# Heads innermost in the position sums and in a second buffer of queries

**Trace summary.** The page is one execution under the profiler, slowest core; times in us unless marked ns, Lnnn a source line. Parts: engine busy times, 40 slices in busy tenths (PEclk is TensorE's granted clock), DMA queues, the critical chain, the costliest instruction groups (busy, mean ns, idle before and its releaser), DMA issues.

```text
span 528.8 us, 11868 instructions
## 1 busy us (share of the span) xinstructions
PE 493.6 (93%) x4448; PEld 465.3 (88%) x4448; DVE 368.9 (70%) x956; ACT 341.3 (65%) x926; POOL 186.8 (35%) x177
## 2 busy tenths in 40 slices
PE   5986898999999999999999999999999888799997
PEld 4985797999999999999999999999988777799996
DVE  5456648877887888788868887878688798732220
ACT  3536687777677858775876678677866767444431
POOL 3816533731643163226313531453236452000000
PEclk9997999999999999999999999999999899799999
DMA  8743021004001200220021002100212100000000
GB/s 219 122 78 97 1 33 30 2 1 61 1 2 16 47 1 2 31 31 2 2 32 30 2 2 33 30 1 2 34 29 68 39 2 1 1 16 16 31 30 30
DMA packets 14163, 15.98 MB, mean 30 GB/s; under 512 B 7582, under 2 KB 11877, under 8 KB 13893
## 3 DMA queue, kind: packets, MB, share of 16 engines
q1 hardware_dynamic: 13842, 14.80, 14.3%
q10 hardware_dynamic: 264, 0.43, 0.3%
HBM read 7.36 MB, written 2.36 MB: 18 GB/s over the span
## 4 chain that ended last, share of the span: by engine, by line
PE 77%; DVE 11%; ACT 4%; issue 3%; POOL 2%; DMA 2%; ACTq 1%; SPq 0%; DVEq 0%; POOLq 0%
PE bank L1001 20%; PE bank L1056 11%; PE bank L1030 8%; PE bank L1020 7%; PE bank L1186 6%; PE bank L1127 6%; PE bank L1050 5%; PE bank L1043 4%; PE bank L1045 3%; PE bank L1044 3%; DVE OT L642 3%; DVE negmax L840 2%; DVE PT_lo L175 2%; ACT P L676 2%; PE bank L976 2%
## 5 line engine op out<-in xcount | busy, mean ns | idle before, releaser
L516 POOL TENSOR_TENSOR P<-P,rden 128x512 f32<-128x512 f32 x96 | 98.9, 1042 | 227.7 <-DVE rden L845 227.7
L676 ACT ACTIVATE P<-bank,negmax 128x256 f32<-128x256 f32 x192 | 89.3, 471 | 11.4 <-DVE negmax L840 10.2
L685 ACT ACTIVATE PT_hi<-bank 128x512 fp32r<-128x512 f32 x96 | 57.5, 599 | 57.3 <-PE bank L1030 57.1
L642 DVE TENSOR_TENSOR OT<-bank,OT 64x225 f32<-64x225 f32 (+2 forms) x224 | 84.7, 378 | 5.4 <-PE bank L1050 0.6
L1030 PE MATMUL bank<-ident,P 128*128 128x128 f32 x384 | 61.8, 284 | 12.2 <-DVE PT_lo L175 9.8
L175 DVE TENSOR_TENSOR PT_lo<-bank,PT_hi 128x512 fp32r<-128x512 f32 x96 | 65.4, 681 | 10.7 <-ACT PT_hi L685 10.3
L840 DVE TENSOR_REDUCE negmax<-bank 128x2 f32<-128x512 f32 x96 | 61.6, 683 | 16.0 <-PE bank L1020 15.9
L1043 PE MATMUL bank<-PT_hi,V_hi 128*128 128x256 f32 x192 | 61.6, 321 | 2.1 <-ACT OT L694 0.7
L1030 PEld LDWEIGHTS bank<-ident,P 128*128 128x128 f32 x384 | 41.9, 142 | 23.0 <-issue 11.1
L1056 PE MATMUL bank<-q_hi,key_hi 128*34 128x90 f32 (+3 forms) x272 | 60.3, 249 | 0.6 <-DVE k_lo L601 0.6
L1056 PE MATMUL bank<-q_lo,key_hi 128*34 128x90 f32 (+3 forms) x272 | 60.8, 250 | 0.0
(11 more groups left out here) (110 smaller groups left out, 1243.4 us busy)
## 6 DMA issues: line engine op xcount, KB each, us to landing
rel_whole<-rel_stage SPq DMA_DIRECT2D x32, 96.0 KB, 3.4
rel_whole<-rel_stage SPq DMA_DIRECT2D x28, 90.0 KB, 2.9
out<-OT SPq DMA_DIRECT2D x8, 192.0 KB, 2.0
raw_sb<-in_qkw SPq DMA_DIRECT2D x3, 384.0 KB, 8.3
raw_sb<-in_qkw SPq DMA_DIRECT2D x6, 192.0 KB, 8.2
val_raw<-in_val_rel SPq DMA_DIRECT2D x3, 264.0 KB, 5.7
pw_sb<-in_proj_w SPq DMA_DIRECT2D x1, 576.0 KB, 4.9
rel_whole<-in_w SPq DMA_DIRECT2D x1, 576.0 KB, 4.3
```

Of the source, the lines that this page charges most:

```text
L516: pool.tensor_tensor(P[h % 3][:], P[h % 3][:], rden[:, h % 4, :].unsqueeze(2).to_broadcast([128, TC, S]), ALU.mult).then_inc(probs_scaled, 1)
L642: ins = eng.tensor_tensor(dst, src, dst, ALU.add)
L676: ins = act.activation(P[h % 3][:, t, :], score_bank[h % 2][:, t * S:t * S + S], ACT.Exp, bias=negmax[:, h % 4, t:t + 1], accum_out=den[:, ...
```

**Starting point.**

| | before |
|---|---|
| median of the timed runs | 529.8 us |
| the profiled execution's own time | 530.75 us |
| its span | 528.8 us |
| mean granted clock of TensorE | 0.984 |
| TensorE busy (matmuls) | 493.6 us, 93% |
| VectorE busy | 368.9 us, 70% |
| ScalarE busy | 341.3 us, 65% |
| GpSimd busy | 186.8 us, 35% |
| chain that ended last: TensorE / VectorE / ScalarE / GpSimd | 77% / 11% / 4% / 2% |

**Task.**

```python
attn = jnp.einsum('bhqd,bhkd->bhqk', q, k) * scale
r_p_k = tab_kv[iv] + tab_kh[ih]
attn = attn + jnp.einsum('bhqd,qkd->bhqk', q, r_p_k) * scale
attn = jax.nn.softmax(attn, axis=-1)
out = jnp.einsum('bhqk,bhkd->bhqd', attn, v)
r_p_v = tab_vv[iv] + tab_vh[ih]
out = out + jnp.einsum('bhqk,qkd->bhqd', attn, r_p_v)
h = tok(x); h = h + attn_block(layernorm(h)); h = h + ffn(layernorm(h))
```

**Modification.** WT is laid out as [partition, token, head]. The queries are evacuated into new buffers near_hi and near_lo, also [partition, token, head pair], single instead of double; the relative keys read these. GpSimd copies them into q_hi and q_lo, [partition, head pair, token], also single now, which the scores read. The copies of the next batch come after heads 3, 7 and 10, and the three stages of placing the relative scores move from after heads 9, 10, 11 to after 8, 9, 11.

```diff
+COPY_Q, PLACE_REL = (3, 7, 10), (8, 9, 11)
+def by_head(t):
+    return t[:].rearrange("p s r -> p r s")
+def by_token(t):
+    return t.rearrange("p r s -> p s r")
...
-        q_hi[1] = sb("q_hi1", [128, PAIRS, S], F32R)
-        q_lo[1] = sb("q_lo1", [128, PAIRS, S], F32R)
-        WT = [sb(f"WT{f}", [3 * REL, HALF, S], F32R) for f in range(2)]
+        q_hi = sb("q_hi", [128, PAIRS, S], F32R)
+        q_lo = sb("q_lo", [128, PAIRS, S], F32R)
+        WT = [by_head(sb(f"WT{f}", [3 * REL, S, HALF], F32R)) for f in range(2)]
...
-        q_hi[0] = sb("q_hi0", [128, PAIRS, S], F32R)
-        q_lo[0] = sb("q_lo0", [128, PAIRS, S], F32R)
+        near_hi = by_head(sb("near_hi", [128, S, PAIRS], F32R))
+        near_lo = by_head(sb("near_lo", [128, S, PAIRS], F32R))
...
+            def copy_q(b, j):
+                pool.wait_ge(moved["q"], b.at(TILES["q"], j + 1))
+                wait(pool, scores_ready, b.at(H, 4 * j + 4 - H))
+                pairs = slice(2 * j, 2 * j + 2)
+                for near, q in ((near_hi, q_hi), (near_lo, q_lo)):
+                    pool.tensor_copy(q[:, pairs, :], near[:, pairs, :]).then_inc(q_copied, 1)
...
-                    if h >= H - THIRDS and b.exists(1):
-                        place_rel(b.after(1), h - (H - THIRDS))
+                    if h in COPY_Q and b.exists(1):
+                        copy_q(b.after(1), COPY_Q.index(h))
+                    if h in PLACE_REL and b.exists(1):
+                        place_rel(b.after(1), PLACE_REL.index(h))
...
-            if j == 0 and kind == "q" and on_act:
-                wait(eng, scores_ready, b.at(H, -H))
+            if kind == "q" and on_act:
+                wait(eng, q_copied, b.at(2 * TILES["q"], 2 * (j + 1 - TILES["q"])))
...
-                        copy(hi[:, pairs, :], whole, SCALE).then_inc(moved_hi["q"], 1)
+                        copy(by_token(hi[:, pairs, :]), by_token(whole), SCALE).then_inc(moved_hi["q"], 1)
...
-                    ins = eng.scalar_tensor_tensor(out=lo[:, pairs, :], in0=whole, scalar=SCALE,
-                                                   in1=hi[:, pairs, :].bitcast(F32), op0=ALU.mult, op1=ALU.subtract)
+                    ins = eng.scalar_tensor_tensor(out=by_token(lo[:, pairs, :]), in0=by_token(whole),
+                                                   scalar=SCALE, in1=by_token(hi[:, pairs, :]).bitcast(F32), op0=ALU.mult, op1=ALU.subtract)
...
+                    pe_.wait_ge(q_copied, b.at(2 * TILES["q"], 2 * (r // 2) + 2))
...
-                terms = ((key_hi, q_hi), (key_hi, q_lo), (key_lo, q_hi))
+                terms = ((key_hi, near_hi), (key_hi, near_lo), (key_lo, near_hi))
```

More of the change, by code:

```diff
@@ L243, in build @@
             gT = [late.enter_context(nc.sbuf_tensor(f"gT{p}", [128, PAIRS, S], F32)) for p in range(2)]
-        q_hi, q_lo = [None] * 2, [None] * 2
-        q_hi[1] = sb("q_hi1", [128, PAIRS, S], F32R)
-        q_lo[1] = sb("q_lo1", [128, PAIRS, S], F32R)
-        WT = [sb(f"WT{f}", [3 * REL, HALF, S], F32R) for f in range(2)]
+        q_hi = sb("q_hi", [128, PAIRS, S], F32R)
+        q_lo = sb("q_lo", [128, PAIRS, S], F32R)
+        WT = [by_head(sb(f"WT{f}", [3 * REL, S, HALF], F32R)) for f in range(2)]
         OT = [sb(f"OT{p}", [128, PAIRS, S]) for p in range(2)]
@@ L318, in build @@
         low_set = sem("low_set")
+        q_copied = sem("q_copied")
         rel_hi_ready = sem("rel_hi_ready")
@@ L503, in add_bias @@
                                    ALU.add).then_inc(bias_added, 1)
+            for j in range(TILES["q"]):
+                copy_q(Batch(0), j)
             pool.wait_ge(hot_placed, 2 * TC)
@@ L584, in evacuate @@
                 pairs = slice(2 * j, 2 * j + 2)
-                hi, lo = (q_hi[p], q_lo[p]) if kind == "q" else (k_hi, k_lo)
+                hi, lo = (near_hi, near_lo) if kind == "q" else (k_hi, k_lo)
                 whole = G[:, :].rearrange("p (r s) -> p r s", r=2)
@@ L1011, in scores @@
                     pe_.wait_ge(rel_ready, b.at(THIRDS, r // 2 + 1))
+                    pe_.wait_ge(q_copied, b.at(2 * TILES["q"], 2 * (r // 2) + 2))
                 wait(pe_, probs_ready, b.at(H, 2 * r))
-                p = b.par
                 for t in range(TC):
                     queries, where = slice(t * 128, t * 128 + 128), slice(t * S, t * S + S)
-                    terms = ((q_hi[p][:, r, queries], k_hi[:, r, :]), (q_lo[p][:, r, queries], k_hi[:, r, :]),
-                             (q_hi[p][:, r, queries], k_lo[:, r, :]), (rel[:, r, queries], key_hot_sb[:]))
+                    terms = ((q_hi[:, r, queries], k_hi[:, r, :]), (q_lo[:, r, queries], k_hi[:, r, :]),
+                             (q_hi[:, r, queries], k_lo[:, r, :]), (rel[:, r, queries], key_hot_sb[:]))
                     for n, (q, k) in enumerate(terms):
@@ L1052, in rel_keys @@
             def rel_keys(out_t, b, cols, queries):
-                terms = ((key_hi, q_hi), (key_hi, q_lo), (key_lo, q_hi))
+                terms = ((key_hi, near_hi), (key_hi, near_lo), (key_lo, near_hi))
                 for n, (key, q) in enumerate(terms):
-                    ins = mm(out_t, key[:, cols], queries(q[b.par]), start=(n == 0), stop=(n == len(terms) - 1))
+                    ins = mm(out_t, key[:, cols], queries(q), start=(n == 0), stop=(n == len(terms) - 1))
                 return ins
```

**After the run.** Slower: a run takes 2.6% more time than it did.

The kernel became slower: 543.48 us (median of four, 542.65 to 545.49) against 529.88 us before (528.55 to 530.93) beside it. The ratio is 1.0264, 95% interval 1.0227 to 1.0300.

A forecast was written before the change was run, and what follows sets the result against it. The prediction took TensorE to bound the middle of the kernel: 5.4 us a batch, 43 us over 8 batches, less 16 us for costs, gave 27 us gained and 503 us, range 489 to 519.

The forecast's parts named there:

- Weighing the other engines by how full they would be: Middle of the kernel: VectorE rises to some 43 us in a 45 us batch, and TensorE starts to wait for it.
- The growth of the writes: Writes of WT, now stepping 24 bytes: VectorE's (422 ns) and ScalarE's were to grow by 0.1 to 0.2 us.
- 16 us off for everything together: Deduction from the 43 us gain for dearer WT writes, GpSimd's copies and runs of 6 streaming below contiguous pace; leaves 27 us.
- The gain of the matmuls: Relative keys and position sums at 0.47 ns a column: 5.4 us a batch, 43 us over 8 batches, all on the path.
- the counts of the prediction: Matmuls per batch: 51 row keys, 45 column keys, 34 position sums of 90 columns and 30 of 102.
- GpSimd's copies, counted little: Six copies a batch on GpSimd, 0.7 to perhaps 1.2 us each, 4 to 7 us in all against 30 idle.
- the slack of the scaled probabilities: Scaled probabilities were said to have about a step of slack, so little was counted for GpSimd's copies.
- The named way to the other side: Both WT writes take twice their time and more, VectorE becomes the bound at nearly 50 us: about 540 us; slower 0.08.

**Why the prediction was wrong.**

The prediction was 503 us, faster; measured were 543.5 us, slower. The main cause is the writes of WT. With heads innermost, a head's 256 sums are written 24 bytes apart: ScalarE's write went from 382 to 646 ns and VectorE's from 422 to 622 ns. With these stepped writes alone, put into a tile that nothing reads, the kernel took 550.6 us against 529.7. With the whole change but the writes made to adjacent numbers elsewhere, it took 521.6 us against 529.4.

- **Weighing the other engines by how full they would be.** The prediction took the kernel to be bound by TensorE and all that its matmuls save to be on the path. That fits the kernel before (busy 49.67 of 50 us), not the one after (45.48 of 50). The step that failed came next: the dearer writes were priced by VectorE's load, "VectorE rises to some 43 us in a batch that would be 45 long", and TensorE was only to start to wait for it. VectorE has 45.4 us of work in a batch (42.80 of 50, times the 53.03 us of a batch), so it alone would have filled the 45 forecast; in the batch that came it was 86% busy and never full. The waits arose all the same, from latency, the time from one step of the loop to the next: the bank of a head's values must be emptied by ScalarE and VectorE before the next head's matmuls may start, and ScalarE's exponentials queue behind the same write. TensorE's waits for that bank rose from none to 13.8 us in 250 us. With the stepped writes alone they were 7.1 us in 200, with VectorE at 81% and ScalarE at 76%.
- **The growth of the writes, 0.1 to 0.2 us each.** Measured 0.26 and 0.20 us. The larger error was the price put on it: 16 us off for everything together, where these writes alone cost 20.9 us, or 2.6 us a batch for 5.6 us of added engine time.
- **The gain of the matmuls, 5.4 us a batch.** Mis-sized. The sum took the pace of contiguous 256-column matmuls, 0.47 ns a column, for all. The 90-column row keys went from 61 to 46 ns and the 102-column column keys from 96 to 61 ns, the position sums from 66 to 57 and from 98 to 60 ns. By the counts of the prediction that is 51 x 15, 45 x 35, 34 x 9 and 30 x 38 ns: 3.8 us a batch, 30 us in all, of which the keys have 2.4 a batch, 19 us. Of these 19, 14 showed once the copies were out of the way: with WT as before and the first copies one head later, the kernel took 515.5 us against 529.7 (ratio 0.9727), 2.0 us less a batch. The part of the position sums, 12 us, showed in no run: with stepped writes, the fast reads changed 1.0388 to 1.0402, within the intervals.
- **GpSimd's copies, counted little.** Only the slack of the scaled probabilities was weighed, and no wait showed a cost there. What had no term is that the first pair ran beside VectorE's normalisation, which went from 373 to 1118 ns. Moving that copy one head later gave back 4.7 us in the changed kernel, and 6.8 us in the one with WT as before (522.4 to 515.5 us).
- **The named way to the other side, 540 us.** Here both writes were to take twice their time and more, adding 5 to 7 us a batch to each of the two engines, with VectorE full. It named the right instructions and came within 4 us, at a chance of 8%. Its condition was too strict, and the nearness of the number is in part luck: the writes took 1.7 and 1.5 times as long, adding 3.2 us a batch to ScalarE and 2.4 to VectorE, which never was full.

Added up as an estimate: of 30 us of faster matmuls 14 reach the time, the writes take 20 to 21 and the first copies 5 to 7, which leaves a loss of 11 to 14 us; measured were 13.6.

On the writes, the Trainium skill, "Vector Engine (DVE) Microarchitecture Reference", section 5.2, says that a VectorE port streams at full rate only while elements come in runs of at least two adjacent 4-byte words from an 8-byte boundary, and its table shows a slower pace for single words stepped on the destination. The traces agree in kind: the queries' low part, written and read in pairs 24 bytes apart, took 689 ns for 512 numbers, as it did with adjacent numbers before, while WT, in single words at the same step, took 200 ns more for 256. The page's figures are for another step, 24 words, where this one is 6: 2.50 ns a column instead of 1.05 would be an estimated 0.37 us more for 256. The measurement decides.

**What to carry to other kernels.**

A layout has a writer and a reader: price the step on both sides, and look at who waits for the writer before weighing how full it is. In a one-buffer hand-over between engines, a longer emptying write can turn into waiting though no engine is full but the consumer: here 5.6 us of added writes cost 2.6 us a batch, with no matmul made faster. A helper's copy has a place in time too: look at what runs beside it. Split a change into its halves: here one is worth 2.7% with its copy well placed, and the other costs 4%.

**What the runs showed of the hardware.**

- Single 4-byte writes 24 bytes apart: ScalarE +264 ns for 256 a partition (about 1.0 ns each), VectorE, which also reads one operand with that step, +200 ns (0.8 ns each). In pairs 24 bytes apart, VectorE lost nothing (689 ns for 512, before and after), ScalarE some 50 ns for 512 (597 to 645, 657 in another run), though both also read the bank in hops of 1 KB there.
- TensorE's moving operand, keys: in runs of 6 numbers 0.60 ns a column (61 ns for 102), in runs of 30 0.51 (46 for 90), in hops of 1 KB 0.68 and 0.94, contiguous 0.47 for 256 columns. The position sums in the same runs took 60 ns for 102 but 57 for 90, and a key matmul of 6 columns takes some 30 ns (in the 42-matmul group, 2.07 us less 21 of 46 ns and 15 of 61). So the pace of short matmuls is not columns alone; what holds the position sums at 57 ns, no run here separates.
- A GpSimd cast of 512 numbers a partition read at 24-byte steps took 1.15 us; a contiguous one of 384 took 0.50, by size an estimated 0.67 for 512.
- Beside GpSimd's casts, VectorE's normalisation takes about three times as long; the casts do not get longer (1.14 and 1.17 us, mean 1.15). Timeline after:

```profile
218.91 1.14 POOL L515 CAST q_hi<-near_hi 128x512 fp32r<-128x512 f32 x1
...
219.12 2.17 DVE L838 TENSOR_SCALAR hn<-h_sb,mv,rstd 128x192 f32<-128x192 f32 x2
220.00 1.17 POOL L515 CAST q_lo<-near_lo 128x512 fp32r<-128x512 f32 x1
```

The two normalisations take 2.17 us, from within the first cast to just after the end of the second, for what takes 0.66 us otherwise. The first ends at 220.17 us, 0.12 after the first cast, the second at 221.29, 0.12 after the second. The Trainium skill, "SBUF — State Buffer", section "SBUF: two separate sides", says that VectorE and GpSimd share one pair of ports as an exclusive lock, held for a whole instruction by whichever came first, when VectorE runs in a two-port mode, or has two inputs in SBUF while the GpSimd instruction reads SBUF. The durations fit that; in which mode the normalisation ran, no run here shows.
